# Two cross-attention layers on eight cores: value bias rows by way of DRAM, a seventh raw slot, whole-grain evacuations, a norm split between ScalarE and VectorE, and fillers

## What was changed

The value bias rows are loaded once to 8 partitions, subtracted once by GpSimd, stored to DRAM and loaded from there broadcast to all partitions, outside the raw slots. There are seven raw slots, and key piece 0 is one load in place of two halves. The key bias isn't added to the keys but subtracted from the bias key, which shifts all scores of a query alike. k and q grains are evacuated by one instruction in place of two. The high part of the first two norms is formed by ScalarE, the low part is a step of its own on VectorE. Six matmuls on zeros stand ahead of TensorE's list, and ScalarE's queue issues a small load from the weights at its start. The order of the other steps is kept. The lists are cut below to the part of the first 35 us.

```diff
-RAW = 6
+RAW = 7
 ORDER = {
     "tensor": """
-        context, l0_keys, l0_queries 0, l0_queries 1, l0_values, l0_scores 0, l0_scores 1, k 0, k 1,
+        fill 6, context, l0_keys, l0_queries 0, l0_queries 1, l0_values, l0_scores 0, l0_scores 1, k 0, k 1,
         l0_transposes 0, l0_transposes 1, l0_out 0, l0_out 1, k 2, k 3, norm_out 0 0, norm_out 0 1, k 4, k 5, q 0,
     "scalar": """
         l0_exps 0, l0_exps 1, split_hi k 2, l0_transposes 0, split_hi q 0, l0_transposes 1, k 0, k 1, k 2,
-        split_hi v 0, k 3, split_hi q 1, k 4, k 5, split_hi q 2, split_hi v 1, exps 0, exps 1, transposes 0,
+        split_hi v 0, k 3, split_hi q 1, k 4, k 5, norm_hi 0 0, norm_hi 0 1, split_hi q 2, split_hi v 1, exps 0, exps 1,
     "vector": """
-        ..., xn 0 0, xn 0 1, norm_out 0 0, norm_out 0 1, split_lo q 1, q 0, q 1, q 2, max 0, ...
+        ..., xn 0 0, xn 0 1, norm_out 0 0, norm_lo 0 0, norm_out 0 1, norm_lo 0 1, split_lo q 1, q 0, q 1, q 2, max 0, ...
     "gpsimd": """
-        split_lo first 1, split_lo q 0, rstd 0 0, key_column 0, key_column 1, rstd 0 1, split_lo v 0, row 0, row 1, ...
+        split_lo first 1, split_lo q 0, rstd 0 0, rows, bq, key_column 0, key_column 1, rstd 0 1, split_lo v 0, ...
     "sync": """
-        ctx, l0w, load first 0, x, load first 1, load k 1, prm, load k 2, load q 0, load row 1, load v 1, load v 0,
-        load row 0, load q 1, load q 2, load k 3, load row 2, load v 2, load row 3, bo, load o 0, load q 3, ...
+        ctx, l0w, load k 0, x, load k 1, rows, prm, load k 2, load q 0, store_rows, row 0, load v 0, load v 1,
+        row 1, load q 1, load q 2, load k 3, row 2, load v 2, row 3, bo, load o 0, load q 3, ...
...
+        bvd_dram = nc.dram_tensor("bv_less_bias_v_rows", (SETS, HG * K), f32).ap()
-        qk = sb("l0_qk", [L0R, 2, R * C], f32r)
+        qk = W["o"][0][0:L0R, SLOTS["o"] - 1, :].rearrange("p (t f) -> p t f", t=2)
+        zeros = cT[:, 0, 0:P]
+        bias_rows = V[0:SETS, VALUES - 1, :, :]
...
             def _(sp):
+                    if step == "rows":
+                        sp.dma_start(bias_rows, rows_all.rearrange("s (t f) -> s t f", t=2)).then_inc(in_loaded["rows"], 16)
+                    if step == "store_rows":
+                        sp.wait_ge(rows_subtracted, 1)
+                        sp.dma_start(bvd_dram, bias_rows[:, 0, :]).then_inc(rows_stored, 16)
+                    if step == "row":
+                        n, = at
+                        sp.wait_ge(rows_stored, 16)
+                        if n >= ROWS:
+                            sp.wait_ge(evac["v"], B * (n - ROWS + 1))
+                        sp.dma_start(bvd[:, n % ROWS, :], bvd_dram[n].partition_broadcast(P)).then_inc(row_loaded[n % ROWS], 16)
                     if step == "load":
                         kind, m = at
                         n = LOADS.index((kind, m))
                         if n >= RAW:
-                            former, f = LOADS[n - RAW]
-                            if former == "row":
-                                sp.wait_ge(row_ready, f + 1)
-                            else:
-                                sp.wait_ge(*lo_count((former, f)))
+                            for low_done in split_done(*LOADS[n - RAW]):
+                                sp.wait_ge(*low_done)
                         dst, loaded, _ = raw_slot((kind, m))
-                        if kind == "row":
-                            src = rows_all[m].partition_broadcast(P)
-                        elif kind == "first":
-                            src, dst = half_of(w_all["qkvo".index("k"), 0], m), raw_part(kind, m)[0]
-                        else:
-                            src = w_all["qkvo".index(kind), m]
-                        sp.dma_start(dst, src).then_inc(loaded, 16)
+                        sp.dma_start(dst, w_all["qkvo".index(kind), m]).then_inc(loaded, 16)
...
             def _(pool):
-                    pool.tensor_tensor(KT[:, n % KEYS, :, :, P],
-                                       prm[:, n * PB + BIASK:n * PB + BIASK + HG].unsqueeze(2).to_broadcast([P, HG, B]),
-                                       ones[:, :].unsqueeze(2).to_broadcast([P, HG, B]), ALU.mult).then_inc(kcol_ready, 1)
+                    bias_key, bk = (prm[:, n * PB + what:n * PB + what + HG].unsqueeze(2).to_broadcast([P, HG, B])
+                                    for what in (BIASK, BK))
+                    pool.tensor_tensor(KT[:, n % KEYS, :, :, P], bias_key, bk, ALU.subtract).then_inc(kcol_ready, 1)
-                    if step == "row":
-                        n, = at
-                        src, loaded, count = raw_slot(("row", n))
-                        pool.wait_ge(loaded, count)
-                        if n >= ROWS:
-                            pool.wait_ge(evac["v"], B * (n - ROWS + 1))
-                        pool.tensor_tensor(bvd[:, n % ROWS, :], src[:, 0:HG * K], src[:, HG * K:2 * HG * K],
-                                           ALU.subtract).then_inc(row_ready, 1)
+                    if step == "rows":
+                        pool.wait_ge(in_loaded["rows"], 16)
+                        pool.tensor_tensor(bias_rows[:, 0, :], bias_rows[:, 0, :], bias_rows[:, 1, :],
+                                           ALU.subtract).then_inc(rows_subtracted, 1)
+                    if step == "bq":
+                        pool.wait_ge(in_loaded["prm"], 16)
+                        pool.tensor_scalar(bq_scaled[:, :, :], ..., SCALE, None, ALU.mult).then_inc(bq_ready, 1)
...
             def _(pe):
+                def fillers(count):
+                    pe.wait_ge(zeros_ready, 1)
+                    for _ in range(count):
+                        pe.matmul(proj_ps[0][:, 0:P], zeros, zeros, start=True, stop=True)
...
             def _(act):
+                act.dma_start(touch[:, :], w_all[:, 0, 0, 0:16]).then_inc(touched, 16)
...
+                    if step == "norm_hi":
+                        norm, b = at
+                        n = B * norm + b + 1
+                        if norm:
+                            act.wait_ge(done["q"], 2 * NHG * norm)
+                        act.wait_ge(ln_scaled, n)
+                        act.activation(hT[0][:, :, b * P:(b + 1) * P], ln_t[:, b, :, :], ACT.Identity).then_inc(ln_hi, 1)
                     if step == "k":
-                        for i in range(2):
-                            h = 2 * half + i
-                            last = act.activation(KT[:, n % KEYS, h, :, 0:P],
-                                                  bank_of(("k", j))[:, i * R:(i + 1) * R].rearrange("p (b t) -> p b t", b=B),
-                                                  ACT.Identity, bias=bias(n, BK, h))
-                        last.then_inc(evac["k"], 1)
+                        act.activation(KT[:, n % KEYS, 2 * half:2 * half + 2, :, 0:P],
+                                       bank_of(("k", j))[:, :].rearrange("p (h b t) -> p h b t", h=2, b=B),
+                                       ACT.Identity).then_inc(evac["k"], 1)
...
             def _(dve):
+                dve.memset(zeros, 0.0).then_inc(zeros_ready, 1)
                     if step == "norm_out":
-                        dve.tensor_copy(hT[0][:, :, rows], ln_t[:, b, :, :]).then_inc(ln_hi, 1)
+                    if step == "norm_lo":
                         dve.wait_ge(ln_hi, n)
                         dve.tensor_tensor(hT[1][:, :, rows], ln_t[:, b, :, :], hT[0][:, :, rows].bitcast(f32),
                                           ALU.subtract).then_inc(hT_ready, 1)
                     if step == "v":
-                        dve.wait_ge(row_ready, n + 1)
+                        dve.wait_ge(row_loaded[n % ROWS], 16 * (n // ROWS + 1))
                     if step == "q":
-                        for i in range(2):
-                            h = 2 * half + i
-                            at_col = n * PB + BQ + h
-                            last = dve.tensor_scalar(QT[:, n % QUERIES, h, :], bank_of(("q", j))[:, i * R:(i + 1) * R],
-                                                     prm[:, at_col:at_col + 1], SCALE, ALU.add, ALU.mult)
-                        last.then_inc(evac["q"], 1)
+                        dve.scalar_tensor_tensor(QT[:, n % QUERIES, 2 * half:2 * half + 2, :],
+                                                 bank_of(("q", j))[:, :].rearrange("p (h r) -> p h r", h=2), SCALE,
+                                                 bq_scaled[:, n, 2 * half:2 * half + 2].unsqueeze(2).to_broadcast([P, 2, R]),
+                                                 ALU.mult, ALU.add).then_inc(evac["q"], 1)
```

More of the change, by code:

```diff
@@ L73 @@
     "tensor": """
-        context, l0_keys, l0_queries 0, l0_queries 1, l0_values, l0_scores 0, l0_scores 1, k 0, k 1,
-        l0_transposes 0, l0_transposes 1, l0_out 0, l0_out 1, k 2, k 3, norm_out 0 0, norm_out 0 1, k 4, k 5, q 0,
-        q 1, q 2, scores 0, q 3, v 0, scores 1, v 1, transposes 0, v 2, scores 2, q 4, values 0, q 5, transposes 1,
```

(117 more changed lines are left out.)

24 lines of the change are left out of this document (removed).

## What the kernel has to compute

```python
# per batch entry: x, ctx are 128 x 256
def first(x1, x2, Wq, bq, Wk, bk, Wv, bv):          # width 16
    q = einsum('bcn,dc->bnd', x1, Wq) + bq
    k = einsum('bcn,dc->bdn', x2, Wk) + bk[:, None]
    v = einsum('bcn,dc->bdn', x2, Wv) + bv[:, None]
    attn = softmax(einsum('bnd,bdm->bnm', q, k), axis=2)
    return einsum('bcm,bnm->bcn', v, attn) + x1

def cross(h, ctx, wq, bq, wk, bk, wv, bv, wo, bo, bias_k, bias_v):   # 16 heads of 128
    qh, kh, vh = h @ wq + bq, ctx @ wk + bk, ctx @ wv + bv
    kh, vh = concat(kh, bias_k), concat(vh, bias_v)                  # one more key and value
    w = softmax(qh . kh / sqrt(128))
    return (w . vh) @ wo + bo

x = first(x, ctx, ...)
x = x + cross(layer_norm(x) * s1 + o1, ctx, ...)     # layer 1
x = x + cross(layer_norm(x) * s2 + o2, ctx, ...)     # layer 2
h = layer_norm(x) * s3 + o3
out = x + gelu(h @ w_fc1 + b_fc1) @ w_fc2 + b_fc2
```

## The kernel as it stood

| what | value |
|---|---|
| device time, median of 3 runs | 173.32 us (173.0 to 174.76) |
| span of the profiled execution, slowest core | 168.3 us |
| spans of the eight cores | 163.5 to 168.3 us |
| TensorE busy | 154.2 us, 92% |
| VectorE, ScalarE, GpSimd busy | 116.9, 99.9, 82.4 us |
| moved by DMA | 24.67 MB |

### Profiler output for the unedited kernel

How to read it: one execution, slowest core, us unless ns; L and a number is a source line. 1 busy time by engine, 2 the same in 40 slices (tenths; PEclk the granted TensorE clock), 3 DMA queues, 4 the chain that set the end, 5 groups by cost and what they waited for, 6 DMA issues and landing times.

```text
span 168.3 us, 3252 instructions; the slowest of 8 cores (163.5 to 168.3 us)
## 1 busy us (share of the span) xinstructions
PE 154.2 (92%) x1154; PEld 145.9 (87%) x1154; DVE 116.9 (69%) x225; ACT 99.9 (59%) x262; POOL 82.4 (49%) x69
## 2 busy tenths in 40 slices
PE   0679895799999799999999999999999999999993
PEld 0259695898999699989999999999989999999993
DVE  0066989658787589986865875866489574785891
ACT  3168865055737897496851368565784748354540
POOL 1020379002289056848398606859673565037420
PEclk9999999789999999999999999999999999999999
DMA  3698882301999964708506606054810000820001
GB/s 100 151 338 258 274 217 90 125 2 38 149 286 310 407 238 170 232 18 282 220 0 243 260 13 239 4 182 194 305 73 0 0 0 6 277 96 4 0 0 62
DMA packets 7871, 24.67 MB, mean 147 GB/s; under 512 B 816, under 2 KB 2352, under 8 KB 7728
## 3 DMA queue, kind: packets, MB, share of 16 engines
q1 hardware_dynamic: 7856, 24.48, 44.9%
HBM read 24.21 MB, written 0.26 MB: 145 GB/s over the span
## 4 chain that ended last, share of the span: by engine, by line
PE 77%; DMA 11%; DVE 5%; issue 2%; ACT 1%; SPq 1%
PE bank L272 52%; PE bank L524 7%; DMA raw<-w_all 7%; PE bank L500 7%; PE bank L553 4%; DMA x<-x_in 4%; PE bank L511 3%; DVE hT_hi L738 2%; DVE wq_lo L284 1%; PE bank L442 1%; PE bank L447 1%; DVE ln_t L730 1%; ACT wq_hi L585 1%; PE bank L482 1%; PE bank L475 1%
## 5 line engine op out<-in xcount | busy, mean ns | idle before, releaser
L383 POOL TENSOR_TENSOR prob<-prob,rinv 128x512 f32<-128x512 f32 x16 | 19.4, 1213 | 28.8 <-DVE rinv L774 28.8
L636 ACT ACTIVATE prob<-bank,nmax 128x129 f32<-128x129 f32 x64 | 22.7, 370 | 7.9 <-DVE nmax L767 7.9
L272 PE MATMUL bank<-hT_hi,wq_hi 128*128 128x256 f32 x64 | 19.6, 305 | 3.8 <-DVE hT_lo L740 2.7
L760 DVE TENSOR_SCALAR qT<-bank,params 128x256 f32<-128x256 f32 x32 | 13.9, 477 | 10.1 <-PE bank L272 10.1
L624 ACT ACTIVATE kT<-bank,params 128x256 f32<-128x256 f32 x32 | 13.2, 476 | 11.7 <-PE bank L272 11.7
L272 PE MATMUL bank<-ctxT_hi,wk_hi 128*128 128x256 f32 x64 | 19.1, 298 | 0.0
L272 PE MATMUL bank<-wo_hi,cTs_hi 128*128 128x256 f32 x64 | 18.8, 294 | 0.1
L272 PE MATMUL bank<-hT_hi,wq_lo 128*128 128x256 f32 x64 | 18.8, 293 | 0.0
L272 PE MATMUL bank<-hT_lo,wq_hi 128*128 128x256 f32 x64 | 18.8, 293 | 0.0
L272 PE MATMUL bank<-ctxT_lo,wk_hi 128*128 128x256 f32 x64 | 18.2, 285 | 0.0
L272 PE MATMUL bank<-ctxT_hi,wk_lo 128*128 128x256 f32 x64 | 18.2, 285 | 0.0
(11 more groups left out here) (99 smaller groups left out, 448.4 us busy)
## 6 DMA issues: line engine op xcount, KB each, us to landing
raw<-w_all SPq DMA_DIRECT2D x33, 512.0 KB, 6.4
raw<-rows_all SPq DMA_DIRECT2D x8, 512.0 KB, 6.3
v<-fc_in SPq DMA_DIRECT2D x1, 1024.0 KB, 5.6
raw<-w_all SPq DMA_DIRECT2D x2, 256.0 KB, 7.5
bo_rows<-bo_all SPq DMA_DIRECT2D x1, 384.0 KB, 11.3
cin<-ctx_in SPq DMA_DIRECT2D x1, 256.0 KB, 3.5
x<-x_in SPq DMA_DIRECT2D x1, 256.0 KB, 7.1
out<-x SPq DMA_DIRECT2D x2, 128.0 KB, 1.7
```

The costliest lines, as they stand in the source:

```text
L272: mm = pe.matmul(out_ap, w[a], m[b], start=first and n == 0, stop=last and n == 2)
L383: pool.tensor_tensor(prob[:, u % 2, :, 0:P], prob[:, u % 2, :, 0:P], rinv[:, u % 2, :].unsqueeze(2).to_broadcast([P, HG, P]), ALU.mult).th ...
L636: last = act.activation(prob[:, u % 2, h, :], score_ps[half][:, j * TS:(j + 1) * TS], ACT.Exp, bias=nmax[:, u % 2, half, j:j + 1], accum_o ...
L760: last = dve.tensor_scalar(QT[:, n % QUERIES, h, :], bank_of(("q", j))[:, i * R:(i + 1) * R], prm[:, at_col:at_col + 1], SCALE, ALU.add, A ...
```

## A guess before measuring

TensorE was taken to bound nearly all of it, with only the time ahead of 58 us able to move. Sum: 173.3 + 8.7 - 1.5 - 0.5 = 180.0 us, range 175.0 to 183.5.

## Timing with the edit

Slower: a run takes 9.3% more time than it did.

The changed kernel took 188.98 us (188.82 to 189.27, 4 runs) against 173.16 us of the kernel before in the same session: a ratio of 1.0929, with a 95% interval of 1.0876 to 1.0982. The profiled execution took 188.82 us, with a span of 187.0 us on its slowest core.

The account below looks back on a forecast made before the run.

Parts of the forecast that it names:

- the first mechanism: Sync queue: the store waits for GpSimd's subtraction, with weight loads v 0, v 1 and q 1 queued behind it; cost 8.7 us.
- a second wait: TensorE's later wait, between 42 and 58 us: removing row loads from the raw slots takes away most, up to 1.2 us.
- The store is issued at 23.7 us and lands 1.7 us later: Sync queue: store_rows follows a GpSimd subtraction of about 1.2 us, begun after rstd 0 0 ends at 22.5 us.
- 2.0 MB behind it land at 279 GB/s, so q 1 is there near 34 us: Sync queue behind the store: row 0, v 0, v 1, row 1 and q 1 take 7.2 us.
- Behind the split of q 1 come 5.3 us: Split 1.06 us, k 4 and k 5 1.5 us, norm_hi and norm_lo twice about 2.7 us, before q 0.
- q 0 starts near 39 us in place of 30.3 us, which costs 8.7 us: TensorE's q 0 starts late behind the delayed loads and ScalarE's in-order list; the sum's one cost, 8.7 us.
- The shorter cast: Norm ahead of q 0: the shorter cast and the later wait together give back about 1.5 us.
- The fillers and the touch: Start of the kernel: fillers and early touch give back some tenths, as all of key 0 stands ahead of x.
- x lands 3 us earlier: Opposite case: touch removes a start-up stall from first weight loads, other waits vanish, 171 us; faster by over 1%: 0.09.

## Review

### Why the prediction was wrong

The prediction was 180.0 us with a range of 175.0 to 183.5 us; 188.98 us lies above it. The direction held, and so did the first mechanism: weight loads held up behind a store that waits for GpSimd. Two steps failed, the time that the loads take behind the store, and a second wait that was thought to go and grew.

**Main cause of the measured outcome.** The sync queue issues strictly in order, and the change put two waits for computing engines into it, ahead of weight loads that depend on neither. First, the store of the subtracted rows waits for GpSimd's subtraction at 24.6 us, and the weight pieces v 0, v 1 and q 1 stand behind it; second, the broadcast load of the fourth set's bias row (row 3) waits until the first set's values are evacuated, at 58.7 us, and the pieces o 0 and q 3 stand behind it. With these entries moved behind the loads, and nothing else altered, the kernel went from 188.98 us (ratio to the kernel before 1.0929) to 174.31 us (1.0113). The first alone gave 178.73 us (1.0367), the second alone 182.03 us (1.0554). The Trainium skill, "DMA: Bandwidth & Descriptors", section "Anatomy of one DMA — SWDGE (gpsimd) path", says that the DMA engines don't wait on semaphores and that a wait happens on the issuing sequencer before dispatch. The trace agrees: no weight load was issued between 6.8 and 26.5 us, though there were seven raw slots and only four pieces had been loaded.

**Step by step.** Times are those of core 2, the slowest of the profiled execution; cores 0, 4 and 7 were nearly as late, and the other four ended some 9 us earlier.

- *The store is issued at 23.7 us and lands 1.7 us later.* It was issued at 24.66 us, as x landed later (10.38 us against 9.54 us on the slowest core before), and landed 1.5 us later. This held.
- *2.0 MB behind it land at 279 GB/s, so q 1 is there near 34 us.* This term was too small. q 1 was split as soon as it had landed, at 39.3 to 39.7 us on the four late cores and at 34.5 to 36.4 us on the other four. The stated parts add up to 32.6 us (23.7 + 1.7 + 7.2), and 34 us has no term for the rest; against 34 us the miss is 5.7 us. From the landing of the store at 26.1 us to the split of q 1 passed 13.5 us in place of 7.2 us. The estimate took the rate of a stretch in which the transfers were already flowing. Here they start from nothing, on all cores within 3 us. Busy time by stretch of core 2 (length, each engine's busy us, granted clock, DMA share, GB/s):

```profile
26.00:28.00 2.00, 1.40 (x12) 1.40 (x13) 1.05 (x3) 0.00 (x0) 0.10 (x1) 1.00 0.00 0
28.00:30.00 2.00, 0.42 (x4) 0.22 (x2) 0.00 (x0) 0.00 (x0) 0.00 (x0) 1.00 0.42 72
30.00:32.00 2.00, 0.00 (x0) 0.00 (x0) 0.00 (x0) 0.00 (x0) 0.00 (x0) 1.00 0.69 229
32.00:40.00 8.00, 2.93 (x12) 2.63 (x12) 0.00 (x0) 1.89 (x3) 2.37 (x1) 0.56 1.02 248
```

- Nothing moved until 28 us and 72 GB/s until 30 us. From 28 us to the split of q 1 the core moved 211 GB/s, by estimate 2.5 MB, more than the 2.1 MB up to q 1: part of the rate went to the loads issued behind it. The four late cores issued the store at 24.0 to 24.7 us, the others at 21.8 to 22.4 us. That the late cores lose more because the others' transfers are already under way is an argument from these times, and no run isolates it.
- *Behind the split of q 1 come 5.3 us on ScalarE and VectorE until q 0, the first product on the normed rows, starts.* They took 4.5 us (39.65 to 44.14 us). This held.
- *q 0 starts near 39 us in place of 30.3 us, which costs 8.7 us.* It started at 43.8 to 44.2 us on the four late cores and at 39.0 to 40.9 us on the others. So the cost was 13.8 us in place of 8.7 us.
- *The removal of the row loads from the slots takes away most of the second wait, up to 1.2 us.* This step failed outright. The wait of TensorE for the piece q 3 grew from 1.2 to 3.4 us. The new wait of row 3 was in the diff, but its place ahead of bo, o 0 and q 3 was not followed up; only the raw slots were. Moving row 3 behind q 3 alone gave 3.7 points (hundredths of the time before) of the 9.3. It is a wait of the late cores: the four early ones have none for q 3.
- *The shorter cast gives some tenths back.* The high part of the norm took 0.42 us on ScalarE in place of 2.04 and 0.60 us on VectorE, but it stands behind the evacuations of k 4 and k 5 in ScalarE's list. Even with the sync and GpSimd lists reordered (170.32 us) TensorE waited 3.1 us for the low part, against 2.7 us before. No gain showed.
- *The clock.* It was left out of the sum. The granted clock was 0.50 (1.2 GHz) after TensorE had idled behind 30 us and again behind 71 us, and the first 36 matmuls from q 0 on took 7.13 us where they had taken 6.03 us (the kernel before had a stretch at 0.50 too, behind 32 us, but a shorter one). TensorE was busy about 3.3 us longer in all, fillers apart. The Trainium skill, "TensorE: Matmul & The Clock Gate", section "What's actually happening", says that the low rate is the default and that activity lifts it; the trace agrees, with 0.50 on return from both waits and 1.00 in the long busy stretch behind them. The first 8 us don't bear it out: the record gives 1.00 there from the start.
- *The fillers and the touch give tenths back, or x lands 3 us earlier.* Neither came. The matmuls on x started at 8.4 to 10.5 us on the eight cores, against 8.8 to 10.3 us before, and the fillers ran in time that TensorE had idled.
- *Not in the prediction:* GpSimd's subtraction and its scaling of bq stand between the two rstd of the norm. With the loads freed, moving both behind the second rstd took the kernel from 174.31 us to 170.32 us (ratios to the kernel before 1.0113 and 0.9893).

### What to carry to other kernels

When a transfer that needs a result of a computing engine goes into an in-order queue, list what stands behind it and when that is needed; put it behind every load that doesn't depend on it. Do this for each new wait of the diff, not for the first alone, and do the same with new small steps in an engine's list: two steps of GpSimd of 1.3 and 0.4 us between the two halves of a norm were behind a wait of TensorE of 3.1 us, which fell to 1.1 to 1.4 us when they moved. And price loads that start from an idle queue by what such a place shows (here 7.1 us from the issue of the first piece to its split, 10.9 us for the third), not by the rate of a stretch in full flow.

### What the runs showed of the hardware that was not expected

- In the run with both sync edits the scaling step of the norm, xn (VectorE, 128x256, one f32 tensor read), took 0.40 us alone and 2.42 us (24.39 to 26.81 us) beside GpSimd's split of 128x1024 (24.32 to 26.66 us). With GpSimd's subtraction beside it (25.02 to 26.28 us) it took 1.35 us (25.08 to 26.43 us). The Trainium skill, "SBUF — State Buffer", section "SBUF: two separate sides", calls the port pair that VectorE and GpSimd share an exclusive lock for a whole instruction, for the VectorE instructions that use it; the traces agree, as the xn ends 0.15 us behind GpSimd's instruction both times.
- Eight cores with one program fell into two groups in the profiled execution (spans of 175.5 to 177.0 us and 185.3 to 187.0 us), with 2 us of difference in the issue of the first store. The median of the cores, 181 us, lies 6 us below the slowest one.
- Six matmuls on zeros kept TensorE busy for 2.93 us ahead of the context. The eight matmuls for the first layer's values, behind the wait for x, took 1.71 us on the slowest core both before and after, and 1.0 to 1.9 us over all cores in both kernels, so the fillers didn't speed them up; TensorE idled 4.3 us between the two. The two matmuls right behind the context took 1.91 us on every core before and 1.0 to 1.9 us after, but they end in time that TensorE then waits for x.
